# Masked scores moved from the PSUM bank to the SBUF tile before their maximum is taken

### What does this kernel compute?

```python
def attention(q, k, v, mask):
    scores = jnp.einsum('bhqd,bhkd->bhqk', q, k) / jnp.sqrt(jnp.float32(HD))
    scores = scores * mask - 10000.0 * (1.0 - mask)
    probs = jax.nn.softmax(scores, axis=-1)
    return jnp.einsum('bhqk,bhkd->bhqd', probs, v)
```

### What was edited?

In mode "mul" the multiplication writes the SBUF tile `pq` instead of the bank, and the reductions read and write that tile in place. The multiplication signals a new semaphore `sA_read`, for which TensorE now waits before it writes the bank again. The wait for the free `pq` tile moves ahead of the multiplication. In mode "sub" the reductions still read the bank; VectorE waits for its own `sA_max` and then raises `sA_read`.

```diff
-        sA_full, sA_max = Signal("sA_full"), Signal("sA_max")
+        sA_full, sA_read, sA_max = Signal("sA_full"), Signal("sA_read"), Signal("sA_max")
...
                     if n >= S_RING:
-                        pe.wait_ge(sA_max.sem, n - S_RING + 1)
+                        pe.wait_ge(sA_read.sem, n - S_RING + 1)
                     return psA[n % S_RING]
...
                     dve.wait_ge(sA_full.sem, n + 1)
-                    if mode == "mul":
-                        m = s_mul[:, :] if a == 0 else z.c_mul
-                        s2 = s[:, :].rearrange("p (h t) -> p h t", h=2)
-                        lk(dve.tensor_tensor(s2, s2, c2(m)[:, qc:qc + 1, :].broadcast_to([P, 2, S]), ALU.mult))
                     q = Q_AT[z.b(it), a, i]
                     if q >= Q_RING:
                         dve.wait_ge(sB_full.sem, B_AT[Q_OF[q - Q_RING]] + 1)
+                    if mode == "mul":
+                        m = s_mul[:, :] if a == 0 else z.c_mul
+                        s2, s = s[:, :].rearrange("p (h t) -> p h t", h=2), pq_tile(q)
+                        dve.tensor_tensor(s.rearrange("p (h t) -> p h t", h=2), s2,
+                                          c2(m)[:, qc:qc + 1, :].broadcast_to([P, 2, S]), ALU.mult).then_inc(sA_read.sem, 1)
+                        dve.wait_ge(sA_read.sem, n + 1)
                     low = s_low[:, :] if a == 0 else z.c_add
...
                     ins.then_inc(sA_max.sem, 1)
+                    if mode != "mul":
+                        dve.wait_ge(sA_max.sem, n + 1)
+                        dve.sem_inc(sA_read.sem, 1)
```

### Where does the old version spend its time?

How to read it: one execution, slowest core, us unless ns; L and a number is a source line. 1 busy time by engine, 2 the same in 40 slices (tenths; PEclk the granted TensorE clock), 3 DMA queues, 4 the chain that set the end, 5 groups by cost and what they waited for, 6 DMA issues and landing times.

```text
span 1076.9 us, 18722 instructions
## 1 busy us (share of the span) xinstructions
PE 894.4 (83%) x6778; PEld 675.2 (63%) x6778; DVE 681.6 (63%) x2151; ACT 675.1 (63%) x1422; POOL 87.3 (8%) x108
## 2 busy tenths in 40 slices
PE   4988988899998879657478989889999798885767
PEld 3666766686777657345356666667777675663555
DVE  3767765536363665975974898383645545778684
ACT  2857755749697977522155687476887879780303
POOL 5010000120001100000001000101100100000000
PEclk9889989899999989889668999999999999996989
DMA  8022023244021404006003022042601200130400
GB/s 288 2 76 51 2 53 72 50 142 93 1 67 40 124 1 99 1 0 167 1 1 118 3 47 54 0 94 80 162 22 38 68 25 21 33 67 1 98 1 19
DMA packets 33737, 61.40 MB, mean 57 GB/s; under 512 B 4336, under 2 KB 25456, under 8 KB 31152
## 3 DMA queue, kind: packets, MB, share of 16 engines
q1 hardware_dynamic: 27088, 37.22, 14.5%
q0 software_dynamic: 5712, 20.58, 5.7%
q10 hardware_dynamic: 848, 2.43, 0.6%
HBM read 51.33 MB, written 8.88 MB: 56 GB/s over the span
## 4 chain that ended last, share of the span: by engine, by line
PE 28%; DVE 16%; ACT 8%; issue 3%; DMA 2%; POOL 1%; SPq 0%; DVEq 0%; POOLq 0%; ACTq 0%
PE psL L677 8%; PE psL L684 4%; PE psB L766 4%; DVE stk L1469 4%; ACT pq L1048 3%; PE psL L822 3%; PE psO L784 2%; ACT pt L1058 2%; PE psA L753 2%; DVE pq L1312 2%; PE psL L705 1%; DVE stk L1472 1%; DVE psA L1303 1%; DVE stk L1465 1%; PE psL L950 1%
## 5 line engine op out<-in xcount | busy, mean ns | idle before, releaser
L1048 ACT ACTIVATE pq<-pq,rmax 128x256 f32<-128x256 f32 (+1 forms) x640 | 325.7, 555 | 37.1 <-DVE rmax L1312 35.0
L1312 DVE CUSTOM_DVE_ANT_0 pq<-psA,pm 128x256 f32<-128x256 f32 (+1 forms) x512 | 229.5, 488 | 140.1 <-PE psA L738 136.4
L1058 ACT ACTIVATE pt<-psB 128x512 f32<-128x512 f32 x384 | 229.8, 601 | 85.6 <-PE psB L766 85.1
L766 PE MATMUL psB<-ident,pq 128*128 128x128 f32 x1536 | 247.2, 289 | 23.8 <-ACT pt L1058 23.6
L766 PEld LDWEIGHTS psB<-ident,pq 128*128 128x128 f32 x1536 | 182.6, 147 | 81.5 <-ACT pt L1058 53.3
L677 PE MATMUL psL<-actT,place 128*128 128x256 f32 x416 | 106.9, 413 | 7.1 <-issue 4.7
L784 PE MATMUL psO<-pt,pm 128*32 128x128 f32 (+1 forms) x2048 | 107.2, 339 | 6.5 <-ACT pt L1058 6.3
L738 PE MATMUL psA<-stk 96*128 96x256 bf16 (+1 forms) x512 | 98.7, 277 | 7.1 <-DVE rmax L1312 5.1
L677 PEld LDWEIGHTS psL<-actT,place 128*128 128x128 f32 x416 | 84.4, 209 | 26.4 <-issue 12.7
L753 PE MATMUL psA<-stk 16*128 16x256 f32 (+1 forms) x512 | 80.2, 433 | 12.1 <-DVE rmax L1312 12.1
L705 PE MATMUL psL<-ident,tok 128*128 128x128 f32 x160 | 29.1, 310 | 67.2 <-DVE tok L1258 57.1
(11 more groups left out here) (156 smaller groups left out, 1102.6 us busy)
## 6 DMA issues: line engine op xcount, KB each, us to landing
stk<-scr_v SPq DMA_DIRECT2D x8, 1024.0 KB, 9.2
place<-in_W_w POOLq DMA_DIRECT2D x4, 1024.0 KB, 6.8
place<-in_W_m POOLq DMA_DIRECT2D x4, 1024.0 KB, 7.8
scr_q<-stk SPq DMA_DIRECT2D x8, 384.0 KB, 2.7
stk<-scr_q SPq DMA_DIRECT2D x8, 384.0 KB
stk<-scr_q SPq DMA_DIRECT2D x8, 256.0 KB
scr_kc<-stk SPq DMA_DIRECT2D x4, 384.0 KB, 2.7
stk<-scr_kc SPq DMA_DIRECT2D x4, 384.0 KB, 4.9
```

The lines of the kernel that those rows point to most:

```text
L766: mm = pe.matmul(t[:, j * P:j * P + P], p[:, j * P:j * P + P], ident[:, :], is_transpose=True, start=(j == 0), stop=True, skip_group_check ...
L1048: ins = act.activation(p[:, j * keys:j * keys + keys], p[:, j * keys:j * keys + keys], ACT.Exp, bias=z.rmax[:, col:col + 1], scale=-1.0)
L1058: act.activation(pt_tile(r, i % 4), psB[n % T_RING][:, :], ACT.Copy).then_inc(p_full.sem, 1)
L1312: ins = dve.tensor_tensor_reduce(pq_tile(q)[:, j * keys:j * keys + keys], s[:, j * keys:j * keys + keys], low, 1.0, -NEG, ALU.add, ALU.min ...
```

### How fast was the old version?

| What | Value |
|---|---|
| median of three runs | 1075.96 us (1075.77 to 1086.15) |
| the profiled execution's own time | 1078.97 us |
| its span | 1076.9 us |
| TensorE matmul busy | 894.4 us (83%) |
| VectorE busy | 681.6 us (63%) |
| ScalarE busy | 675.1 us (63%) |
| chain that ended last, by engine | PE 28%, DVE 16%, ACT 8% |
| mean granted TensorE clock | 0.93 |

### What did the forecast say?

TensorE's 12.1 us of waits for the score bank's release in self and cross attention were the ceiling of the direct gain. The sum was 1076 - 6 + 1 = 1071 us, with a range of 1059 to 1082 us.

### Did it help?

Change in run time: +0.78%.

The changed kernel takes 1084.03 us (median; 1082.26 to 1087.51), the kernel before 1075.96 us (1069.93 to 1088.88), over 19 runs each. The ratio is 1.0078, with a 95% interval of 1.0061 to 1.0095: slower by about 8 us. The profiled execution after has a span of 1081.1 us, the one before 1076.9 us.

The account below looks back on a forecast made before the run.

Parts of the forecast that it names:

- The failed step: Latent and grouped attention: of 26 us more VectorE work, 1 us reaches the path, as VectorE idles 136.4 us for scores.
- The size of the hold: Latent and grouped attention: VectorE waits an estimated 0.1 us for its own reduction in each of 256 tiles, 26 us.
- Half of the 12.1 us: Self and cross attention: of TensorE's 12.1 us of waits for bank release, half reaches the end, minus 6 us.
- almost wholly: Self and cross attention: releasing the bank 0.8 us earlier takes TensorE's wait for it, 0.39 us in one stretch, away.
- the early release: Self and cross attention: bank released after the multiplication, at about 89.90 instead of 90.71, 0.8 us earlier.
- expected to shrink by up to 20 ns: VectorE in self and cross attention: 0 to 20 ns counted on each instruction, with number and shape unchanged.
- The way to a slower kernel: Later release and VectorE's longer turn reach the path in half of 256 tiles: 13 us against 6, 1083 us.

### Why was the prediction wrong?

The forecast was 1071 us, 5 us faster, with a range up to 1082 us; the kernel took 1084 us. The main cause is the hold in the latent and grouped attention, where VectorE waits for its own reduction and then raises a second semaphore after each of 256 tiles: that part alone made the kernel 1.46% slower (1091.4 us against 1077.0 us), and with that part alone undone the changed kernel took 1071.4 us. Between the change with the hold and without it lie 1.2%, 13 us (1.0078 less 0.9958). The profiles of the two are 11.3 us apart in span, and 9.5 us of that stand between matmuls with TensorE's full clock in both.

- **The failed step: of the hold, 1 us was put on the path, because VectorE idles 136.4 us for scores in these tiles.** 13 us arrived. The idle time is a sum of waits of up to 10.4 us between bursts; inside a burst the tiles follow back to back, each reduction is pushed 0.3 us later, and so is what hangs on it. VectorE's waits for scores did fall by 26.1 us, about what it now waited for itself (26.4 us), and still TensorE came to wait for it: in the profiles without and with the hold TensorE's idle time went from 183.3 to 191.3 us, and its matmuls were busy for 3.3 us more. In all three profiles with the hold it idled 188.9 to 191.3 us, in the five without it 181.2 to 184.3 us. Of the 8.0 us of idle time, 2.3 us are longer waits for the copies behind the exponentials and 3.6 us for the normalised attention.
- **The size of the hold was wrong by tile, and nearly right in sum by luck.** It was put at 0.1 us for each of 256 tiles, 26 us, from the 0.08 us of the accumulator reading. What was measured is 26.4 us in 101 waits, and 5.7 us in 21 more that the profile puts down to the SBUF tile: consecutive reductions of 512 scores went from 0.66 to 0.96 us apart, 0.3 us more, and where VectorE had to wait for scores anyway the hold was hidden. The estimate took the wait for the end of one instruction. What costs is a chain: the accumulator reading ends, the separate instruction that waits and raises follows, the next wait follows that one by 0.11 us, and the reduction by another 0.11 us. With the wait alone the reductions were 0.73 us apart and the kernel took 1075.6 us, with the raising alone 0.66 us and 1070.7 us; neither came near the 0.96 us and 1083 to 1084 us of both.
- **The self and cross attention part had the right sign and about the right size, but by luck.** Half of the 12.1 us that TensorE waited for the bank was to reach the end, 6 us; the part alone measured 0.42% faster, 4.5 us (interval 0.14 to 0.69%). TensorE's wait for the bank fell to 4.6 us in this part alone and 4.4 us in the whole change, less than the "almost wholly" of the forecast, and what was saved came back as other waits: TensorE was idle for 182.5 us before and for 183.3 us with this part alone. What became shorter is the busy time of the same 6778 matmuls, from 894.4 to 886.5 us, with the lower clock granted for 135 us in place of 152 us. The forecast had no term for the clock. In the runs it was 0.937 on average with this part alone (0.933 to 0.941, 12 runs) and 0.932 before (0.925 to 0.938, 48 runs); at the same 0.933 both took 1075 to 1077 us, in three runs each.
- **That the early release carries this gain was right, what the move to SBUF costs was not.** The instructions were expected to shrink by up to 20 ns. The multiplications did, from 696 to 687 ns, but the reductions in place in SBUF took 437 to 439 ns in place of 422, so VectorE got about 3 us more work (256 times 16 ns, less 128 times 9 ns). With the tile in SBUF and the bank released late the kernel took 1081.8 us, 0.5% slower than before. The early release is therefore worth about 10 us beside that kernel, not 6, and pays for the move as well.
- **The way to a slower kernel was named with the right time, 1083 us, but only half of its mechanism holds.** It blamed the longer turn of VectorE and the later release of the bank together, at 0.1 us in half of the 256 tiles. With the hold kept and the bank released at the same signal as before the kernel took 1083.3 us, so the later release adds nothing that was measured, and the turn became longer by 0.3 us where it counted. That the time came out is luck.

The Trainium skill bears on the wait and on the raise. Its page "PSUM — Partial Sum Buffer", section "Engine vs sequencer instructions", says that a semaphore raised by the sequencer is no sign that the engine's earlier work is complete; by that the raising needs the wait in front of it here. The trace agrees: in the kernel that raised a semaphore without the wait, all 256 raises came before the accumulator reading of their tile was over, 0.2 to 2.1 us ahead of its end. A kernel that releases the bank by such a raise was not run. Its page "Perfetto Trace Analysis", sections "Sequencer-only Instruction (DRAIN, etc)" and "DVE / Act Engine Instruction (TENSOR_ADD, Activation, etc)", says that a VectorE instruction waits in a queue while the sequencer goes on decoding, but that the sequencer itself stands still in a wait of its own instruction. The trace agrees: with the wait on the reduction, the separate wait for the SBUF tile and the scores was passed while the reduction before still ran, and the tiles were 0.73 us apart; with the wait on an instruction of its own they were 0.96 us apart.

The mean granted clock was measured in every run, and it says more than one profile of each kernel. With the masked tile in SBUF, the late release had 0.928 on average (0.921 to 0.933) and the early release 0.937 (0.933 to 0.941), 12 runs each; the whole change, early release with the hold, had 0.931 (0.929 to 0.933) in 19 runs. So the early release raises the clock and the hold lowers it, beyond the scatter of the runs. In the kernel before, unchanged from run to run, a clock higher by 0.01 goes with a time shorter by 9 to 11 us (a straight line through its 29 and its 19 runs on two chips). By that, 8 to 9 of the 10 us between late and early release, and 6 to 7 of the 13 us of the hold, go with the clock. Both are estimates; the 9.5 us at full clock in the profiles would leave the clock less of the hold. What stays open is how the release and the hold move the clock, and how the time divides exactly: at full clock in both, the profile with the self and cross attention part alone is still 2.8 us shorter than the one before.

### What carries over to other kernels?

When one signal is split in two, so that one kind of tile can release a buffer early, let the waiting engine wait for a different signal by kind of tile (it is known when the program is built) rather than make the other kind raise the new signal by hand: the first took 1071.4 us, the second 1084 us. A raise behind a wait on the same engine costs the wait, the raise and every wait queued behind them, here 0.3 us a tile, and idle time of that engine summed over the whole run doesn't show that there is room for it; look whether its instructions follow back to back inside the bursts. Before a few microseconds are put down to a wait that became shorter, compare the idle time of the waiting engine in all and the granted clock of the runs: here the wait for the bank fell by 7.5 us, the idle time didn't, and the clock rose.

### What did the runs show of the hardware?

- A wait that stands directly ahead of an engine instruction cost VectorE 0.07 us between two reductions (0.66 to 0.73 us), and raising a semaphore without a wait nothing (0.66 us); a wait with a raise behind it 0.30 us (0.96 us). The raise without a wait came before the engine's work was done, in 256 of 256 tiles.
- The masked minimum reduction of 128x256 took 437 to 439 ns with its scores in SBUF and written in place, and 421 to 422 ns with its scores in PSUM; the multiplication of 128x512 took 686 to 687 ns writing to SBUF and 695 to 696 ns writing to PSUM.
- The granted clock of the first pass through self and cross attention followed the release. In all three profiles with the late release it was 0.89 to 0.90 in both of the stretches 27 to 108 and 108 to 215 us; in all five with the early release it was 0.92 to 0.96 in the first and 0.95 to 0.97 in the second, a mix of the levels 2.4 and 1.2 GHz with less of the lower. The kernel with the masked tile in SBUF and the late release differs from the kernel before at full clock by less than half a microsecond; its profile has a lower clock in the second pass (0.89 against 0.93 from 535 to 745 us), and its runs a lower mean (0.928 against 0.932).
- With nothing changed between its 48 runs, the kernel before took 1068.9 to 1072.9 us when the granted clock was 0.936 to 0.938 on average, and 1079.7 to 1083.0 us when it was 0.926 to 0.927.
